# The low part of du formed by TensorE and copied by ScalarE, with new places for mean, correction and dt

## The chip, the cores and the metric

One Trainium2 chip, all 8 of its cores run the same program, each on its own part of the batch for all but the first layer. The metric is the device time in microseconds of the slowest core, from one execution; the median over runs is given. The kernel is written by hand in Bass: one instruction stream for each engine, with semaphores between them. TensorE is PE in the views (PEld its weight loads), VectorE DVE, ScalarE ACT, GpSimd POOL, SyncE (which only starts DMAs here) SP.

## The reference

Four layers follow one another on an input of 32 x 64 x 56 x 56:

```python
x = L0(x)   # two 3x3 convolutions with sign weights, batch norms over the whole batch, residual, relu
x = L1(x)   # layer norm over the channels, then a Mamba block on four chunks of 16 channels
x = L2(x)   # grouped 1x1, 3x3, 1x1 convolutions and a residual
x = L3(x)   # four directional scans over rows and columns, 9 taps wide
```

The change lies in L1, whose core is this (L = 3136 positions, 32 inner channels, 16 states):

```python
xi, z = split(x @ in_proj)
u = silu(causal_conv(xi, 4 taps) + conv_b)
dt, B, C = split(u @ x_proj)
delta = softplus(dt @ dt_proj + dt_b)
h = h * exp(delta * A) + (delta * u) * B      # for each position, channel and state
y = (h * C).sum(states) + u * D
out = x + (y * silu(z)) @ out_proj
```

"du" below is delta * u.

## The kernel before

Every core runs L0's convolutions for all pairs of images, since the batch norm needs the statistics of the whole batch, keeps its own 4 images, and then runs L1 to L3 on them. Two barriers separate the convolutions from one another and from the tile stage.

**The tile stage** is 28 tiles (`TILES` = 4 images x 7 stretches) of 448 positions. A tile has 16 units (`UN`), one for each group of 8 channel rows by 16 states, on 128 partitions. In unit j of a tile the engines do this:

- TensorE spreads du from its 128 rows to the rows of a unit (`spread_du`, L676 and L677): it multiplies a selection matrix with du's high part and with its low part, and adds both in PSUM. It runs 3 units ahead. The units 3, 7, 11 and 15 (`POOLED`) get du by DMA instead.
- ScalarE makes the decay exp(delta * A) (`decay`, L689, L686), 2 units ahead.
- VectorE multiplies du with B (`drive`, L699), one unit ahead, and scans over the positions (`scan`, L727, L725). It writes scan after scan in one order.
- GpSimd multiplies the states of two units with C (`times_c`, L736), and du with B for the pooled units (`pool_drive`, L705); TensorE sums over the states (`sum_states`, L747, the fourth sum called `last3` in unit 0 of the next tile).

**Tasks at fixed places.** Beside that, each engine does the work of later and earlier tiles at the places in the tables `PE_AT`, `ACT_AT`, `DVE_AT`, `POOL_AT` and `SP_AT`, whose keys are units; inside a unit the list order holds. For TensorE these are the convolution taps of u (L476), z (L486), dt (L490), B and C (`bc0`, `bc1`, L498), the layer norm's mean `lnc` (L501) and variance `lnv` (L504), the correction `over` (L494 and L496), the output's projection (L766, L767), the products of L2 (`conv0` to `conv5`, L799, L805) and steps of L3's first scan (`step0`, `step1`, L951, from tile 6 on). The layer norm's tasks fall in the even tiles 0 to 22, its `ln_sum` on VectorE (L551) in the odd ones 1 to 21.

**How du gets its two parts.** GpSimd makes du in `dlt[:, 1]` in unit 0 (`delta_times_u`, L618). The products take fp32r operands, so ScalarE rounds du to fp32r in unit 5 (`high_part`, L624), and VectorE subtracts that from du (`low_part`, L628, semaphore `split`). TensorE waits for `split` when it reaches unit 0 of the tile that du belongs to, at its own unit 13.

**How delta is made.** TensorE's dt goes to PSUM; ScalarE takes |x|, relu(x) and exp(-|x|) from it (L519, L521, L523), then in `log_one_plus` ("dt2", L582 to L585) the logarithm's two terms; TensorE adds both with the matrix `unit` (`over`), VectorE finishes in `log_sum` (L604, semaphore `d_log`) and GpSimd adds relu and log to delta (L610).

**Two banks for all tasks.** The tasks u, z, dt, bc0, bc1, lnc, lnv and over write to two PSUM banks in turn: the bank is the task's number in `ORDER`, even or odd, and `wait_bank` makes TensorE wait until the reader of the task before the last is done with its bank. That reader is ScalarE for all but `over`, whose reader is VectorE's `log_sum`.

**Row steps.** VectorE adds a row of L3 in units 6 and 9 (L971), the gate of the tile before is in unit 2 (`gate`, L755), which waits for `last3`.

Of the kernel before, what the change touches and what calls it, by code (L numbers as in the profile page):

```python
# [20 lines left out]
P = 128  # L21
# [18 lines left out]
         6: ["bc0"], 7: ["step1"], 8: ["sum0"], 9: ["lnc"], 10: ["conv0", "conv1", "conv2"],  # L40
         11: ["conv3", "conv4", "sum1"], 12: ["bc1", "over"], 13: ["lnv"], 15: ["conv5", "sum2"]}
ACT_AT = {5: ["high", "silu", "u", "z", "exp", "evacuate"], 6: ["relu"], 8: ["bc0"], 9: ["dt"],
          10: ["line0", "dt2"], 11: ["lnc"], 12: ["shift"], 14: ["bc1", "lnv"], 15: ["line1", "convolved"]}
DVE_AT = {2: ["gate"], 5: ["low"], 6: ["row0"], 9: ["row1"], 14: ["log"],
# [12 lines left out]
def at(table, first, left_out, tile, j):  # L57

    names = list(table.get(j, ()))
    if tile:  # L60
# [9 lines left out]
         if n[:2] in ("bc", "ln", "z", "dt") or n in ("tap0", "over")]  # L70
# [21 lines left out]
def build(nc, x_pairs, x_own, pack_a, pack_c, pack_r, pack_d, pack_s, out):  # L92
# [22 lines left out]
    with ExitStack() as ctx:  # L115
# [12 lines left out]
        wdt = sb(ctx, "wdt", [P, P])  # L128
        nega = sb(ctx, "nega", [P, UN])
# [284 lines left out]
        def numbered(name, tile):  # L414

            if name in ("u", "z", "dt", "over"):
                return tile + 2 if tile + 2 < TILES else None
            if name in BC:
                return tile + 1 if tile + 1 < TILES else None
            return STARTED.get(tile - 1)  # L420
# [36 lines left out]
        def wait_bank(pe, task):  # L457

            if PLACE[task] < 2:
                return  # L460
            name, n = ORDER[PLACE[task] - 2]
            if name in BC:
                since(pe, "bc_ready", n * 2 + int(name[2:]) + 1)
            else:
                since(pe, {"lnc": "centred", "lnv": "var_copied", "z": "sz_ready", "u": "u_ready", "dt": "d_relu", "over": "d_log"}[name], n + 1)
# [15 lines left out]
        def pe_task(pe, name, n):  # L481
# [6 lines left out]
            elif name == "dt":  # L488
                pe.wait_ge(S["u_ready"], n + 1)
                mm = pe.matmul(out_, wdt[:, :], u[:, n % 4, :], start=True, stop=True)  # L490
            elif name == "over":
# [120 lines left out]
        def delta_times_u(g, n):  # L612
# [5 lines left out]
            g.tensor_tensor(dlt[:, 1, :], dlt[:, 0, :], u[:, n % 4, :], ALU.mult).then_inc(S["delta_u"], 1)  # L618

# [577 lines left out]
        def _(a):  # L1197
# [64 lines left out]
            for tile in range(TILES):  # L1262
                for j in range(UN):
# [3 lines left out]
                    for name in at(ACT_AT, ACT_FIRST, ("high",), tile, j):  # L1267
# [3 lines left out]
                        elif name == "exp":  # L1271
                            if tile + 2 < TILES:
                                a.preload_act_table_set("natural_log_exp_and_others")  # L1273
                        elif name == "shift_first":
# [43 lines left out]
        def _(v):  # L1318
# [9 lines left out]
            for s in range(2):  # L1328
                for k in range(4):
                    v.tensor_tensor(wtap[:, s, k, :], wrs("conv_in", s, P), wrs("taps", k, P), ALU.mult)  # L1330
            mix_copy(v)
# [238 lines left out]
```

## Time and profile before

| | us |
|---|---|
| three runs | 1583.8, 1611.85, 1547.66 |
| their median | 1583.8 |
| the profiled execution | 1549.5 |
| its span on the slowest core | 1547.5 (the eight: 1538.1 to 1547.5) |
| mean granted clock of TensorE on the eight | 0.993 to 0.999 |

The page is made from the profiled execution. It gives each engine's busy time, the busy share in 40 slices of the span (a digit is tenths), and the costliest groups of instructions by line. The tile stage is the stretch in which all of TensorE, VectorE, ScalarE and GpSimd are busy, from about 610 us to 1330 us after the start; before it are the two convolutions, after it the rest of L3.

### The profile page before, as it was taken

The page shows a single profiled execution, that of the slowest core. Times are in us where ns is not written, and L with a number is a line of the kernel's source. Part 1 is how long each engine was busy: PE and PEld are TensorE (multiplying, and loading weights), DVE is VectorE, ACT ScalarE, POOL GpSimd, SP SyncE. Part 2 cuts the span into 40 slices and gives each one's busy share as a digit, 9 for nine tenths or more (in the row PEclk, how much of TensorE's full clock was granted, in tenths as well). Part 3 has the DMA queues.
Part 4 walks back from the last instruction along what each step waited for, and adds up shares of the span by engine and source line. Part 5 has one row for each costly group of instructions (what it writes and reads, how often), then busy time and mean ns, then how long its engine had stood idle before and what let it go on. Part 6 is the DMA issues. An engine that isn't in the chain of part 4 may idle for free.

```text
span 1547.5 us, 35060 instructions; the slowest of 8 cores (1538.1 to 1547.5 us)
## 1 busy us (share of the span) xinstructions
PE 1489.9 (96%) x13990; PEld 1177.6 (76%) x13990; DVE 1193.2 (77%) x1911; ACT 761.6 (49%) x1344; POOL 635.7 (41%) x411
## 2 busy tenths in 40 slices
PE   8999999999999998889999999999999998999999
PEld 8999999999999995334545555555555554899999
DVE  6777777776555556899999999999999999433444
ACT  0000000244343325877878887778877785244322
POOL 0000000000000000879988899889899888300000
PEclk9999999999999999999999999999999999999999
DMA  6755545245223212888777878787768788000001
GB/s 191 248 192 186 202 173 187 92 120 156 100 84 100 89 45 56 211 216 211 212 202 204 227 195 219 189 232 199 214 190 224 195 234 213 3 4 5 5 38 54
DMA packets 123347, 236.59 MB, mean 153 GB/s; under 512 B 26544, under 2 KB 109872, under 8 KB 123184
## 3 DMA queue, kind: packets, MB, share of 16 engines
q1 hardware_dynamic: 118288, 207.73, 48.9%
q10 hardware_dynamic: 4896, 26.62, 4.3%
q8 instruction: 110, 1.80, 0.5%
q14 instruction: 53, 0.43, 0.1%
HBM read 190.95 MB, written 43.35 MB: 151 GB/s over the span
## 4 chain that ended last, share of the span: by engine, by line
PE 53%; PEld 14%; DVE 13%; issue 9%; ACT 8%; DMA 2%; POOL 1%; PEldq 0%; SPq 0%; DVEq 0%; ACTq 0%; POOLq 0%
PE ps L282 21%; PE ps L951 14%; PEld ps L282 14%; DVE ps L699 5%; DVE da L727 3%; PE ps L799 3%; PE ps L747 3%; PE ps L476 2%; PE ps L676 2%; PE ps L677 2%; DVE da L725 1%; ACT da L689 1%; PE ps L498 1%; PE ps L501 1%; ACT L1273 1%
## 5 line engine op out<-in xcount | busy, mean ns | idle before, releaser
L282 PE MATMUL ps<-xparts,signs 128*128 128x392 f32 x3072 | 569.0, 347 | 6.6 <-ACT signs L1201 3.8
L282 PEld LDWEIGHTS ps<-xparts,signs 128*128 128x128 f32 x3072 | 567.4, 189 | 8.2 <-ACT signs L1201 4.3
L736 POOL TENSOR_TENSOR room<-da,bsp 128x896 f32<-128x896 f32 x224 | 442.1, 1977 | 64.2 <-DVE da L725 51.9
L727 DVE TENSOR_TENSOR_SCAN da<-da,ps 128x449 f32<-128x449 f32 (+1 forms) x336 | 355.7, 1073 | 3.2 <-ACT da L689 3.2
L1404 POOL MEMSET seld<- 128x2048 f32 x1 | 1.8, 1816 | 588.2 <-DVEq L193 588.2
L326 DVE BATCH_NORM_STATS2 stats<-ps 128x6 f32<-128x392 f32 x256 | 145.0, 567 | 103.2 <-PE ps L282 103.2
L689 ACT ACTIVATE da<-da,nega 128x448 f32<-128x448 f32 x336 | 210.5, 660 | 3.1 <-DMA da<-delta_copy 2.5
L699 DVE TENSOR_TENSOR ps<-ps,bsp 128x448 f32<-128x448 f32 x336 | 204.6, 609 | 5.3 <-PE ps L677 5.1
L676 PE MATMUL ps<-parts,seld 128*128 128x448 f32 x336 | 191.9, 571 | 9.7 <-DVE da L727 9.2
L971 DVE SCALAR_TENSOR_TENSOR pv<-ps,R 128x56 f32<-128x56 f32 (+1 forms) x394 | 95.5, 242 | 131.9 <-PE ps L951 128.7
L951 PE MATMUL ps<-pv,early 128*64 128x56 f32 x6600 | 193.5, 220 | 0.7 <-ACT pv L1001 0.6
L951 PEld LDWEIGHTS ps<-pv,early 128*64 128x64 f32 x6600 | 193.0, 138 | 1.2 <-ACT pv L1001 0.9
L1232 ACT ACTIVATE xpad<-yin,bn 64x1568 f32<-64x1568 f32 x60 | 102.1, 1702 | 151.0 <-DVE xparts L306 124.7
L676 PEld LDWEIGHTS ps<-parts,seld 128*128 128x128 f32 x336 | 63.2, 188 | 98.6 <-issue 58.0
L325 DVE COPY yout<-ps 128x392 f32<-128x392 f32 x144 | 81.3, 564 | 71.9 <-PE ps L282 68.0
L1213 ACT ACTIVATE nega<-wc 128x16 f32<-128x16 f32 x1 | 0.2, 216 | 263.4 <-DVE yout L325 263.4
L705 POOL TENSOR_TENSOR da<-da,bsp 128x448 f32<-128x448 f32 x112 | 123.2, 1100 | 0.0
L677 PE MATMUL ps<-parts,seld 128*128 128x448 f32 x336 | 122.8, 365 | 0.0
L725 DVE TENSOR_TENSOR_SCAN da<-ps,da 128x449 f32<-128x449 f32 (+1 forms) x112 | 120.7, 1078 | 0.0
L686 ACT ACTIVATE ps<-dsp,nega 128x448 f32<-128x448 f32 x112 | 70.9, 633 | 100.5 <-DVE da L725 100.4
L747 PE MATMUL ps<-room,wc 128*32 128x448 f32 x896 | 116.4, 554 | 1.4 <-POOL room L736 1.3
L306 DVE TENSOR_TENSOR xparts<-xpad,xparts 128x1682 fp32r<-128x1682 f32 x62 | 117.4, 1894 | 0.0
(142 smaller groups left out, 1577.3 us busy)
## 6 DMA issues: line engine op xcount, KB each, us to landing
da<-delta_copy SPq DMA_DIRECT2D x336, 224.0 KB, 5.0
xpad<-in_x_pairs SPq DMA_DIRECT2D x31, 841.0 KB, 5.3
da<-delta_u_copy SPq DMA_DIRECT2D x112, 224.0 KB, 4.8
dsp<-delta_copy SPq DMA_DIRECT2D x112, 224.0 KB, 4.6
y_pairs<-yout ACTq DMA_DIRECT2D x30, 784.0 KB, 5.2
yin<-y_pairs SPq DMA_DIRECT2D x30, 784.0 KB, 4.4
delta_copy<-dlt SPq DMA_DIRECT2D x28, 224.0 KB, 1.9
delta_u_copy<-dlt SPq DMA_DIRECT2D x28, 224.0 KB, 5.6
```

Source lines behind the costliest of these rows:

```text
L282: mm = pe.matmul(ps[:, b * QT + q, 0:QN], signs[:, layer, kx * 2 + ab, :], xparts[:, b, part, q * QR + ab:q * QR + ab + QR, kx:kx + W], st ...
L326: v.bn_stats(stats[:, n * QT + q, :], ps[:, b * QT + q, 0:QN]).then_inc(s["psum_free"], 1)
L676: pe.matmul(drives(j % 4), seld[:, j, :], parts[:, n % 2, 0, :], start=True, stop=False)
L677: pe.matmul(drives(j % 4), seld[:, j, :], parts[:, n % 2, 1, :], start=False, stop=True).then_inc(S["du_spread"], 1)
L689: a.activation(elements(j, 1, n), elements(j, 1, n), ACT.Exp, scale=nega[:, j:j + 1])\
L699: v.tensor_tensor(du, du, bsp[:, n % 2, 0, :], ALU.mult).then_inc(S["dbu_done"], 1)
L705: g.tensor_tensor(elements(j, 1, n), elements(j, 1, n), bsp[:, n % 2, 0:1, :], ALU.mult)\
L725: v.tensor_tensor_scan(a, d, a, 0.0, ALU.mult, ALU.add).then_inc(S["scan_done"], 1)
L727: v.tensor_tensor_scan(a, a, d, start, ALU.mult, ALU.add).then_inc(S["scan_done"], 1)
L736: g.tensor_tensor(prod[:, j % 8:j % 8 + 2, :], elements(j, 2, n), bsp[:, n % 2, 1:2, :].to_broadcast([P, 2, T]), ALU.mult).then_inc(S["pro ...
L747: mm = pe.matmul(ps[DI * grp:DI * (grp + 1), Y_BANK, 0:T], wcs("reduce_n", b, DI), prod[:, (b * GR + grp) % 8, :], start=False, stop=(b == 3))
L951: mm = pe.matmul(scan_bank(m, images)[half], scan_weights(d, s)[:, half], pv[:, (m - 1) % 4, images, s:s + HALF], start=(s == 0), stop=(s ...
```

## The change

`low` becomes a task of TensorE in unit 9 of a tile, for the tile after it: the product of `unit` and du, and, added in the same bank, the product of a new matrix `minus` (the negative of `unit`, made once in fp32r by VectorE during the setup) and du's high part. ScalarE copies the difference from the bank to `parts` in unit 10, and increments `split`. VectorE's `low` goes, but in tile 0 (`DVE_FIRST`), and the one ahead of the tiles stays too. `low` is one more member of the bank order.

The mean `lnc` goes from the start of unit 9 to the end of unit 10 on TensorE, the correction `over` from the end of unit 12 to unit 11 ahead of `sum1`, and on ScalarE dt goes from unit 9 to unit 8 and bc0 from 8 to 9.

```diff
@@ -37,11 +37,11 @@
 
 
 PE_AT = {0: ["tap0", "tap1", "last3"], 1: ["tap2"], 2: ["tap3"], 3: ["z", "step0"], 4: ["project"], 5: ["dt"],
-         6: ["bc0"], 7: ["step1"], 8: ["sum0"], 9: ["lnc"], 10: ["conv0", "conv1", "conv2"],
-         11: ["conv3", "conv4", "sum1"], 12: ["bc1", "over"], 13: ["lnv"], 15: ["conv5", "sum2"]}
-ACT_AT = {5: ["high", "silu", "u", "z", "exp", "evacuate"], 6: ["relu"], 8: ["bc0"], 9: ["dt"],
-          10: ["line0", "dt2"], 11: ["lnc"], 12: ["shift"], 14: ["bc1", "lnv"], 15: ["line1", "convolved"]}
-DVE_AT = {2: ["gate"], 5: ["low"], 6: ["row0"], 9: ["row1"], 14: ["log"],
+         6: ["bc0"], 7: ["step1"], 8: ["sum0"], 9: ["low"], 10: ["conv0", "conv1", "conv2", "lnc"],
+         11: ["conv3", "conv4", "over", "sum1"], 12: ["bc1"], 13: ["lnv"], 15: ["conv5", "sum2"]}
+ACT_AT = {5: ["high", "silu", "u", "z", "exp", "evacuate"], 6: ["relu"], 8: ["dt"], 9: ["bc0"],
+          10: ["line0", "low", "dt2"], 11: ["lnc"], 12: ["shift"], 14: ["bc1", "lnv"], 15: ["line1", "convolved"]}
+DVE_AT = {2: ["gate"], 6: ["row0"], 9: ["row1"], 14: ["log"],
           15: ["ln_sum"]}
 POOL_AT = {0: ["delta_u"], 3: ["times_rstd"], 14: ["delta"]}
 SP_AT = {1: ["copy"], 8: ["copy_u"], 5: ["ln_load"], 14: ["weights"]}
@@ -67,7 +67,7 @@
 POOLED = (3, 7, 11, 15)
 
 TASKS = [{"tap0": "u"}.get(n, n) for j in range(16) for n in PE_AT.get(j, ())
-         if n[:2] in ("bc", "ln", "z", "dt") or n in ("tap0", "over")]
+         if n[:2] in ("bc", "ln", "z", "dt") or n in ("tap0", "over", "low")]
 TASKS_FIRST = [n for name in TASKS for n in ((name, "over_first") if name == "z" else (name,))]
 
 
@@ -126,6 +126,7 @@
         wc = sb(ctx, "wc", [P, ncc])
         wtap = sb(ctx, "wtap", [P, 2, 4, P])
         wdt = sb(ctx, "wdt", [P, P])
+        minus = sb(ctx, "minus", [P, P], F32R)
         nega = sb(ctx, "nega", [P, UN])
         lw = sb(ctx, "lw", [P, 6, P])
         bt = sb(ctx, "bt", [P, 16])
@@ -415,7 +416,9 @@
 
             if name in ("u", "z", "dt", "over"):
                 return tile + 2 if tile + 2 < TILES else None
-            if name in BC:
+            if name == "low" and tile == 0:
+                return None
+            if name in BC or name == "low":
                 return tile + 1 if tile + 1 < TILES else None
             return STARTED.get(tile - 1)
 
@@ -462,7 +465,7 @@
             if name in BC:
                 since(pe, "bc_ready", n * 2 + int(name[2:]) + 1)
             else:
-                since(pe, {"lnc": "centred", "lnv": "var_copied", "z": "sz_ready", "u": "u_ready", "dt": "d_relu", "over": "d_log"}[name], n + 1)
+                since(pe, {"lnc": "centred", "lnv": "var_copied", "z": "sz_ready", "u": "u_ready", "dt": "d_relu", "over": "d_log", "low": "split"}[name], n + 1)
 
         def tmp_bank(task):
             return ps[:, TMP_BANK + PLACE[task] % 2, 0:T]
@@ -488,6 +491,12 @@
             elif name == "dt":
                 pe.wait_ge(S["u_ready"], n + 1)
                 mm = pe.matmul(out_, wdt[:, :], u[:, n % 4, :], start=True, stop=True)
+            elif name == "low":
+
+                pe.wait_ge(S["delta_u"], n + 1)
+                pe.matmul(out_, wcs("unit", 0, P), dlt[:, 1, :], start=True, stop=False)
+                pe.wait_ge(S["high"], n + 1)
+                mm = pe.matmul(out_, minus[:, :], parts[:, n % 2, 0, :], start=False, stop=True)
             elif name == "over":
 
                 pe.wait_ge(S["d_ln"], n + 1)
@@ -616,6 +625,11 @@
             g.wait_ge(S["u_ready"], n + 1)
             g.wait_ge(S["delta"], n + 1)
             g.tensor_tensor(dlt[:, 1, :], dlt[:, 0, :], u[:, n % 4, :], ALU.mult).then_inc(S["delta_u"], 1)
+
+        def low_copy(a, n):
+
+            a.wait_ge(S["tmp_done"], PLACE[("low", n)] + 1)
+            a.copy(parts[:, n % 2, 1, :], tmp_bank(("low", n))).then_inc(S["split"], 1)
 
         def high_part(a, n):
 
@@ -1271,6 +1285,9 @@
                         elif name == "exp":
                             if tile + 2 < TILES:
                                 a.preload_act_table_set("natural_log_exp_and_others")
+                        elif name == "low":
+                            if tile and tile + 1 < TILES:
+                                low_copy(a, tile + 1)
                         elif name == "shift_first":
                             ln_shift(a, 1)
                         elif name == "dt_first":
@@ -1328,6 +1345,7 @@
             for s in range(2):
                 for k in range(4):
                     v.tensor_tensor(wtap[:, s, k, :], wrs("conv_in", s, P), wrs("taps", k, P), ALU.mult)
+            v.tensor_scalar(minus[:, :], wcs("unit", 0, P), -1.0, None, ALU.mult)
             mix_copy(v)
             v.wait_ge(S["wdt_mm"], 1)
             v.tensor_copy(wdt[:, :], ps[:, 7, 0:P]).then_inc(S["ready"], 1)
```

## Rows read from the trace of the kernel before

**Rows 1.** The page: busy us by engine; group L736 (busy, mean ns, idle before).
```profile
PE 1489.9 (96%) x13990; PEld 1177.6 (76%) x13990; DVE 1193.2 (77%) x1911; ACT 761.6 (49%) x1344; POOL 635.7 (41%) x411
...
L736 POOL TENSOR_TENSOR room<-da,bsp 128x896 f32<-128x896 f32 x224 | 442.1, 1977 | 64.2 <-DVE da L725 51.9
```

**Rows 2.** Windows: busy us of each engine, clock, DMA; tiles 1-5, 6-21, 22-25.
```profile
650.86:779.53 128.67, 115.02 (x499) 58.15 (x498) 125.81 (x160) 99.10 (x174) 116.23 (x75) 0.99 0.82 209
779.53:1185.85 406.32, 395.26 (x2234) 227.57 (x2233) 395.63 (x536) 326.31 (x595) 363.97 (x234) 1.00 0.78 210
1185.85:1284.12 98.27, 96.42 (x561) 56.05 (x560) 96.85 (x133) 78.14 (x142) 85.89 (x58) 1.00 0.83 215
```

**Rows 3.** Order in time, VectorE, an LN tile: start, us, what [idle before].
```profile
936.65 0.90 DVE L628 TENSOR_TENSOR parts<-dlt,parts 128x448 fp32r<-128x448 f32 x1
937.47 1.08 DVE L727 TENSOR_TENSOR_SCAN da<-da,ps 128x449 f32<-128x449 f32 x1
...
951.06 0.62 DVE L604 SCALAR_TENSOR_TENSOR ds<-ps,dexp 128x448 f32<-128x448 f32 x1 [1.12 <-PE ps L496]
```

**Rows 4.** Source view of L628 (ns: min/median/max), then what L604 waited for.
```profile
L628 DVE TENSOR_TENSOR parts<-dlt,parts x28: 592/785/3537, 610.7 to 1289.2; 128x448 fp32r<-128x448 f32 x28
...
  PE ps L496: 15.5, 12
```

**Rows 5.** Order in time, TensorE, an odd tile from cut to cut.
```profile
805.07 0.47 PE L676 MATMUL ps<-parts,seld 128*128 128x448 f32 x1
...
820.80 1.02 PE L498 MATMUL ps<-u,wc 128*128 128x448 f32 x2
821.66 0.92 PE L494 MATMUL ps<-dln,wc 128*128 128x448 f32 x2
822.41 0.92 PE L496 MATMUL ps<-dw,wc 128*128 128x448 f32 x2
...
823.37 0.37 PE L677 MATMUL ps<-parts,seld 128*128 128x448 f32 x1
823.57 0.36 PE L676 MATMUL ps<-parts,seld 128*128 128x448 f32 x1
...
827.82 0.96 PE L747 MATMUL ps<-room,wc 128*32 128x448 f32 x8
828.71 0.47 PE L676 MATMUL ps<-parts,seld 128*128 128x448 f32 x1
```

**Rows 6.** Order in time, TensorE, an LN tile from cut to cut.
```profile
930.52 0.47 PE L676 MATMUL ps<-parts,seld 128*128 128x448 f32 x1
...
937.04 0.99 PE L490 MATMUL ps<-u,wdt 128*128 128x448 f32 x2 [0.21 <-ACT u L513]
...
942.79 0.37 PE L677 MATMUL ps<-parts,seld 128*128 128x448 f32 x1
943.95 1.02 PE L501 MATMUL ps<-early,wc 128*128 128x448 f32 x2 [0.80 <-ACT drelu L521]
...
951.26 0.91 PE L504 MATMUL ps<-xsq,wc 128*128 128x448 f32 x2
...
957.16 0.47 PE L676 MATMUL ps<-parts,seld 128*128 128x448 f32 x1
```

**Rows 7.** Order in time, ScalarE, the same LN tile.
```profile
941.75 0.54 ACT L527 COPY bsp<-ps 128x448 f32<-128x448 f32 x1
...
942.75 0.63 ACT L519 ACTIVATE dabs<-ps,wc 128x448 f32<-128x448 f32 x1
943.26 0.64 ACT L521 ACTIVATE drelu<-ps,wc 128x448 f32<-128x448 f32 x1
...
944.98 0.59 ACT L582 ACTIVATE dln<-dexp 128x448 f32<-128x448 f32 x1
...
946.07 0.58 ACT L585 ACTIVATE dw<-dw 128x448 f32<-128x448 f32 x1
```

**Rows 8.** Order in time, GpSimd, beside the L628 of group 3.
```profile
937.02 2.50 POOL L736 TENSOR_TENSOR room<-da,bsp 128x896 f32<-128x896 f32 x1
```

## The prediction

> **What bounds the kernel now.** I read the page first: over the whole span TensorE is busy 96%, VectorE 77% [rows 1]. These are means over stages with different limits, and the change touches the tile stage alone, so everything below is about its 28 tiles. The windows by stretch come next. In tiles 6 to 21 (406.32 us for 16 tiles, 25.40 each) both TensorE (395.26 busy) and VectorE (395.63) are busy 97% at granted clock 1.00, which is the 2.4 GHz level [rows 2]. Two engines that are both nearly full is the whole difficulty: which of them would be the limit if the other had less to do?
>
> VectorE's order in time answers for one side. The scans and drives follow one another without a gap, and in a tile that also has the normalisation's mean and variance (even tiles, "LN tiles") it stands still 1.12 us before L604, the log's sum, for TensorE's L496 [rows 3]. By the source view this wait comes 12 times, 15.5 us in total, one of them in tile 0 [rows 4].
>
> For TensorE busy time says little, since its ends are modelled; I take distances between starts. Cut TensorE's tiles at the first L676 after last3. In an odd tile from 805.07 to 828.71 it takes 23.64 us with starts that follow one another at a regular pitch [rows 5]. In the LN tile from 930.52 to 957.16 it takes 26.64 us, of which it waits 0.2 before L490 (for u) and, from 942.99 (L677 at 942.79 and its pitch of 0.20) to 943.95, 0.96 before L501, for ScalarE's drelu [rows 5, 6]. Its own work is then 25.5 in an LN tile. So of a pair of tiles that lasts 50.8 us (406.32 / 8), TensorE needs 49.1 for itself and VectorE 50.8 less about 1.1 of waiting, 49.7. TensorE's slack is 1.7 us a pair, 0.8 a tile. VectorE sets the pace by a hair, and in LN tiles it already waits for TensorE.
>
> **The change part by part.**
> *VectorE loses `low`.* Tiles 1 to 26 drop one L628 each. It costs 0.82 us in the sequence (936.65 to 937.47, 0.08 less than its duration of 0.90) [rows 3]; the median duration is 0.785, the longest 3.54 [rows 4]. 25 x 0.7 + 3.46 = 21 us of VectorE's own time. The `low` of tile 0 stays.
> *TensorE gains `low`,* 26 tasks: a 32-bit product of `unit` with the du tile, which is two instructions, the same form as L494, whose pitch to L496 is 0.75 (821.66 to 822.41), and one fp32r product of the form of L677, pitch 0.20 (823.37 to 823.57) [rows 5]. That is 0.95 a task, 24.7 in all. The trace does not show this pair. Its lower bound is nothing, where it fits in a wait that TensorE has anyway; the upper one is its durations not overlapped with what follows, 0.92 + 0.37 = 1.29 [rows 5], 9 us more over 26 tasks. I take 0.95, since weight loads are hidden in exactly these neighbours.
> *ScalarE gains a copy* out of PSUM, the form of L527: 0.54 us, pitch 0.42 [rows 7]. ScalarE is busy 326 of 406 us [rows 2], and waits elsewhere for VectorE's scans; cover of 5 us a tile. Were the cover gone, it would be 11 us. Behind the copy in ScalarE's order stand dt's logs (L582 to L585, to 946.65) and the decay of unit 13. TensorE's `over` waits for L585, but between `low` and `over` it has unit 10 and half of unit 11 to issue, more than 2 us against the copy's 0.42 and the logs' 1.67 (944.98 to 946.65) [rows 7]. Free.
> *The moves.* ScalarE does dt before bc0 and before the decay of unit 11. In the trace bc0's copy and that decay take 941.75 to 942.75, and drelu ends at 943.90 [rows 7]; without them ahead it ends near 942.9. TensorE reaches the unit at 942.99. So the 0.96 us wait for drelu goes, and the new `low`, which now has the bank that waits for drelu, fits in its place. The correction (`over`) goes ahead of sum1 and bc1, some 1.7 us earlier on TensorE (0.89 for a sum, L747 at 827.82 to 828.71, and 0.86 for bc1, L498 at 820.80 to 821.66 [rows 5]), so the 1.12 us that VectorE waits for L496 shrinks. The mean's product lies at the end of unit 10, behind bc0's bank. No DMA, no SyncE or GpSimd step is moved.
> *New bank waits.* The banks alternate, and `low` shifts who waits for whom. In LN tiles the variance's product (`lnv`, unit 13) now waits for d_log, which VectorE makes only at unit 14. Behind it on TensorE stand the next spreads. It is harmless while VectorE is not behind. `lnv` began at 951.26, 20.7 us after the tile's cut [rows 6]; less 1.2 of waits and plus 0.95 it comes at 20.5. `over` ends ahead of it by one spread (0.4), a sum and bc1 (1.75), at 18.3, L604 takes 0.6, so d_log is there at 19 and the margin is about 1.5 us.
>
> **The sum.** Tiles 6 to 21: VectorE's pair falls from 49.7 to about 48.3, TensorE's rises from 49.1 to 49.1 + 1.9 = 51.0. TensorE takes the lead, and 51.0 against 50.8 is +0.2 a pair, +1.6 for eight. Tiles 22 to 25 (98.27 us now [rows 2]): one LN tile, 26.45, and three of 24.6: 100.2, +1.9. Tile 26 has no taps, VectorE leads: -0.5. Tiles 1 to 5 have no row steps, TensorE is busy 115.02 of 128.67 us [rows 2] and 5 x 0.95 fits; here VectorE's saving counts: 3.46 + 4 x 0.7, and two waits of 1.3 (15.5 / 12), together 8.9; I take 8, as TensorE may give back the second wait only in part. Sum: -8 + 1.6 + 1.9 - 0.5 = -5. The profiled execution took 1549.5 us (its span 1547.5), which gives 1544.5, a ratio of 0.997.
>
> The three runs shown have a median of 1583.8, 2.2% above the profiled execution, and reach from 1547.66 to 1611.85. The same ratio makes 1579 of the median; that is the number I give, and the range has to cover that spread too.
>
> **A rule weighed.** The matmul row of the page is busy 97% in the stage, while weight loads take 227.57 of 406.32 us, 56% [rows 2]. The Trainium skill (Perfetto Trace Analysis, Identifying the Most-Contended Engine) says that TensorE's matmul busy share does not measure headroom and that the weight-load share should be looked at, and that the engine of highest occupancy be relieved first. By it TensorE has room and VectorE is the limit; that would give the first rival's sum. The pitches of rows 5 speak against it: what is pipelined is not idle there.
>
> A second one: `low` has both inputs in SBUF, and beside it GpSimd's L736 takes 2.50 us (937.02) against a mean of 1.98 [rows 1, 8]. The Trainium skill (GPSIMD Engine Reference, Specifications) says that GpSimd contends with VectorE instructions of two SBUF inputs; this row agrees, and by it GpSimd gets back up to 0.4 a tile. GpSimd does not lead in my sum, so this changes nothing in it.
>
> **Rivals.**
> *1. TensorE has room after all, VectorE stays the limit.* All of 21 us is gained, and 11 of the 12 waits for L496, 14 us [rows 4]. 1549.5 - 35 = 1514.5 at the very best, more likely half of it, 1532. For it: VectorE's 395.63 of 406.32 us and its gapless order [rows 2, 3]. Against it: 23.64 + 0.95 = 24.6 is TensorE's own in an odd tile, and 26.45 in an LN tile. Chance 0.13.
> *2. TensorE leads and keeps its waits.* The waits for u and for ScalarE, 1.2 us a pair, remain or come back at `low` or `lnc` for 10 pairs, +12, and at last3 TensorE waits for GpSimd's products as it does in some odd tiles, up to 0.8 a pair, +8: 1544.5 + 20 = 1564.5. For it: ScalarE works in one piece from u to L585 with no gap [rows 7]. Against it: as VectorE gets ahead, ScalarE's and GpSimd's starts come earlier. Chance 0.18.
> *3. Slower: `lnv` waits for VectorE's log.* If VectorE is as far behind TensorE as the spreads allow (unit 13 needs only scan 12), VectorE has a drive, two scans and the log ahead of it, 0.5 + 1.0 + 1.0 + 0.5 = 3.0 us, less one spread of 0.4: 2.6 us in each of 12 LN tiles, 31 us: 1575, slower by 1.7%. It begins to cost when TensorE arrives more than 1.5 us earlier against VectorE than I reckon. Against it: VectorE has 48.3 us of work in a pair of 51.0, so it will be waiting there, not late. Chance 0.08.
> *Forecast:* TensorE takes the lead and the change gives back what it gains: 0.58, its own range 1540 to 1553 on the profiled execution's scale. Rest (something not seen, either sign): 0.03.
>
> **Chances and range.** About 2% is what a measurement of this kernel can tell from no change. Of rival 1 only the top reaches 2% faster: 0.04. Of rivals 2 and 3 a sum of both, and the rest, reach 2% slower: 0.07. Within 2%: 0.89. On the profiled scale the cases reach from 1532 to 1575. The median can fall anywhere in the spread of the runs shown, whose low end is 1548 and high end 1612: 1539 to 1614.
>
> **What would show it.** Right: TensorE's odd tile 24.6 us from cut to cut and the LN tile 26.3 to 26.5 with no wait before `low`; VectorE with 1 to 3 us of waiting a pair, at the gate (L755), L604 or the drives, for TensorE; L628 twice only; the first five tiles shorter by 8 us and the rest not. Wrong: VectorE still gapless and tiles of 24.5 us (rival 1); waits of TensorE before `low`, `lnc` or last3 (rival 2) or before the variance's product for VectorE's L604 (rival 3); `low` with a pitch other than 0.95; exp or delta arriving late at the scans.

## The result and the profile after

The changed kernel takes 1553.72 us (median of 8 runs, 1552.37 to 1555.98). The ratio to the kernel before, timed in turn with it, is 1.0031 with a 95% interval of 1.0020 to 1.0042. Within 2%, as forecast, but to the other side: the sum said 5 us less, it became some 5 us more. The median of all eight runs of the kernel before is 1550.34 us, not the 1583.8 of the first three; in some executions of any version the cores of one die show a lower granted clock and the time is longer, two of those three were such, and the ratios here are made without them.

From the page after: the busy times and the group of the drives (a drive is VectorE's product of du and B, see above).

```profile
PE 1508.6 (97%) x14068; PEld 1193.1 (77%) x14068; DVE 1178.1 (76%) x1886; ACT 776.4 (50%) x1370; POOL 626.8 (40%) x411
...
L713 DVE TENSOR_TENSOR ps<-ps,bsp 128x448 f32<-128x448 f32 x336 | 205.6, 612 | 27.6 <-PE ps L691 26.8
```

VectorE's busy time fell by 15 us and TensorE's rose by 19 against [rows 1], and the drive (L713, L699 before) now waits 26.8 us for TensorE's spreads. The windows by stretch, on the slowest core: tiles 1 to 5, 6 to 21 and 22 to 25 (length first, then the busy time of TensorE, its weight loads, VectorE, ScalarE and GpSimd, the granted clock, DMA).

```profile
651.74:776.44 124.70, 116.88 (x514) 60.60 (x514) 120.16 (x153) 101.66 (x179) 113.24 (x73) 1.00 0.80 216
776.44:1188.10 411.66, 407.57 (x2282) 236.88 (x2280) 388.27 (x519) 335.83 (x611) 357.91 (x233) 1.00 0.76 206
1188.10:1288.04 99.94, 99.31 (x573) 58.40 (x572) 95.17 (x129) 80.56 (x146) 84.66 (x58) 1.00 0.78 211
```

Against [rows 2] tiles 6 to 21 are 5.3 us longer (forecast +1.6) and tiles 22 to 25 1.7 longer (forecast +1.9). For tiles 1 to 5 core 0 had 128.67 before, of which 3 us are one L628 of 3.54. Core 7, the slowest now, had no such instruction; its window before:

```profile
648.18:773.88 125.70, 113.67 (x499) 57.84 (x498) 123.01 (x159) 99.21 (x174) 116.55 (x74) 1.00 0.82 213
```

So that core gained 1.0 us there (forecast 8); core 0 gained 4.0 (124.67 after) and its span went from 1547.5 to 1547.8. In the mean of the eight cores the span grew by 5.4 us.

VectorE in order of time after, an odd tile (gates at 904.75 and 930.68) and the first part of an LN tile: the two logs (L613), the drives of unit 16 behind them (L713 at 924.24 and 950.52), the norm's sum (L560), the gate (L769), and a scan that waited for ScalarE's decay.

```profile
922.51 0.59 DVE L613 SCALAR_TENSOR_TENSOR ds<-ps,dexp 128x448 f32<-128x448 f32 x1
924.24 0.63 DVE L713 TENSOR_TENSOR ps<-ps,bsp 128x448 f32<-128x448 f32 x1 [1.13 <-PE ps L691]
...
925.78 0.96 DVE L560 SCALAR_TENSOR_TENSOR early<-early,bn 128x448 f32<-128x448 f32 x1
...
930.68 0.59 DVE L769 TENSOR_TENSOR yg<-ps,sz 128x448 f32<-128x448 f32 x1
...
948.20 1.09 DVE L741 TENSOR_TENSOR_SCAN da<-da,ps 128x449 f32<-128x449 f32 x1 [0.33 <-ACT da L703]
949.20 0.60 DVE L613 SCALAR_TENSOR_TENSOR ds<-ps,dexp 128x448 f32<-128x448 f32 x1
950.52 0.63 DVE L713 TENSOR_TENSOR ps<-ps,bsp 128x448 f32<-128x448 f32 x1 [0.72 <-PE ps L691]
...
956.35 0.62 DVE L769 TENSOR_TENSOR yg<-ps,sz 128x448 f32<-128x448 f32 x1 [0.20 <-PE ps L761]
```

The wait has moved. Before it stood at the log (L604); now `over` comes in time, and VectorE stands still one instruction later, at the drive of unit 16, for the spread: 1.13 us in the odd tile, 0.72 in the LN tile. TensorE over the same two tiles, from cut to cut (a cut is the first L690 after last3):

```profile
904.61 0.47 PE L690 MATMUL ps<-parts,seld 128*128 128x448 f32 x1
...
916.64 0.91 PE L497 MATMUL ps<-dlt,wc 128*128 128x448 f32 x2
917.04 0.71 PE L499 MATMUL ps<-parts,minus 128*128 128x448 f32 x1
917.59 0.36 PE L690 MATMUL ps<-parts,seld 128*128 128x448 f32 x1
...
923.84 0.36 PE L691 MATMUL ps<-parts,seld 128*128 128x448 f32 x1
...
928.30 1.39 PE L761 MATMUL ps<-room,wc 128*32 128x448 f32 x8
929.61 0.47 PE L690 MATMUL ps<-parts,seld 128*128 128x448 f32 x1
...
936.13 0.99 PE L493 MATMUL ps<-u,wdt 128*128 128x448 f32 x2 [0.21 <-ACT u L522]
...
956.21 0.47 PE L690 MATMUL ps<-parts,seld 128*128 128x448 f32 x1
```

`low` costs 0.95 us on TensorE, 916.64 to 917.59, as reckoned. The odd tile takes 25.00 us (904.61 to 929.61), of which 0.42 is a wait for GpSimd's products in last3 (928.30 to 929.61 is 1.31, the four sums need 0.89 [rows 5]); 24.58 is its own, forecast 24.6. The LN tile takes 26.60 with 0.36 of waiting before L493 for u (936.13, where the spread ahead of it, at 935.57 with its pitch of 0.20, would have let it start at 935.77). Own work of a pair, by these readings: 50.8. In tiles 6 to 21 a pair takes 51.5 (411.66 / 8). Four of the eight pairs are like this one; in the other four the odd tile takes its own 24.6 with no wait for GpSimd, and the LN tile 26.7, with more of the waiting for u. The waits of VectorE and of TensorE over tiles 6 to 25 (us in total, times, longest):

```profile
DVE ps L713 <- PE ps L691: 18.8, 21, 1.2
DVE da L741 <- ACT da L703: 4.1, 15, 0.3
```

```profile
PE ps L493 <- ACT u L522: 3.2, 9, 1.1
PE ps L497 <- ACT drelu L530: 1.0, 1, 1.0
```

In tile 0 there is a wait that the kernel before does not have. TensorE reaches the variance's product (`lnv`, L513) and stands 2.26 us for VectorE's log (L613), which is the reader of its bank. On core 7, TensorE's instruction and then the stretch behind it, and the same stretch on core 3 (the number behind GpSimd's is the granted clock):

```profile
644.79 1.40 PE L513 MATMUL ps<-xsq,wc 128*128 128x448 f32 x2 [2.26 <-DVE ds L613]
```

```profile
644.80:648.60 3.80, 3.80 (x14) 1.79 (x14) 3.09 (x5) 2.34 (x5) 3.80 (x3) 0.56 0.70 184
```

```profile
644.80:648.60 3.80, 3.80 (x18) 1.75 (x18) 3.80 (x6) 2.84 (x6) 3.80 (x3) 1.00 0.67 185
```

All eight cores have the wait (2.26 to 2.27). On six of them, core 7 among these, the granted clock was at its lower level (1.2 GHz) for 3.4 us about the wait's end, and from the start of the log to the gate VectorE took 7.4 to 7.6 us; on cores 3 and 4, at 1.00, it took 6.13, and on every core before 6.04. So the wait itself cost 0.1 us and what came with the lower clock 1.3 to 1.5; in the mean of the eight cores tile 0 is 1.2 longer.

### The profile page after: what moved, and what is told of

Its sections match the earlier page's. It is cut to its first block, busy times and chain, and to the rows that moved or that the text cites. A ratio compares the mean times of both kernels' runs of the same rounds, so it can differ in the third digit from the quotient of the medians.

```text
span 1551.0 us, 35243 instructions; the slowest of 8 cores (1547.2 to 1551.0 us)
## 1 busy us (share of the span) xinstructions
PE 1508.6 (97%) x14068; PEld 1193.1 (77%) x14068; DVE 1178.1 (76%) x1886; ACT 776.4 (50%) x1370; POOL 626.8 (40%) x411
## 4 chain that ended last, share of the span: by engine, by line
PE 62%; PEld 18%; issue 6%; DVE 6%; ACT 6%; DMA 0%; POOL 0%; PEldq 0%; DVEq 0%; ACTq 0%; SPq 0%; POOLq 0%
PEld ps L283 18%; PE ps L283 18%; PE ps L965 16%; PE ps L761 4%; PE ps L813 4%; PE ps L690 3%; PE ps L479 3%; PE ps L691 3%; PE ps L507 2%; DVE ps L713 2%; PE ps L497 1%; PE ps L758 1%; ACT L1284 1%; PE ps L505 1%; PE ps L503 1%
## 5 line engine op out<-in xcount | busy, mean ns | idle before, releaser
L750 POOL TENSOR_TENSOR room<-da,bsp 128x896 f32<-128x896 f32 x224 | 437.6, 1957 | 86.5 <-DVE da L739 36.4
L713 DVE TENSOR_TENSOR ps<-ps,bsp 128x448 f32<-128x448 f32 x336 | 205.6, 612 | 27.6 <-PE ps L691 26.8
L690 PE MATMUL ps<-parts,seld 128*128 128x448 f32 x336 | 190.4, 567 | 6.0 <-DVE da L741 5.6
L690 PEld LDWEIGHTS ps<-parts,seld 128*128 128x128 f32 x336 | 63.6, 189 | 95.8 <-issue 54.5
L719 POOL TENSOR_TENSOR da<-da,bsp 128x448 f32<-128x448 f32 x112 | 118.9, 1061 | 0.0
L761 PE MATMUL ps<-room,wc 128*32 128x448 f32 x896 | 112.8, 553 | 0.7 <-POOL room L750 0.7
```

The costliest lines, as they stand in the source:

```text
L690: pe.matmul(drives(j % 4), seld[:, j, :], parts[:, n % 2, 0, :], start=True, stop=False)
L713: v.tensor_tensor(du, du, bsp[:, n % 2, 0, :], ALU.mult).then_inc(S["dbu_done"], 1)
L719: g.tensor_tensor(elements(j, 1, n), elements(j, 1, n), bsp[:, n % 2, 0:1, :], ALU.mult)\
L750: g.tensor_tensor(prod[:, j % 8:j % 8 + 2, :], elements(j, 2, n), bsp[:, n % 2, 1:2, :].to_broadcast([P, 2, T]), ALU.mult).then_inc(S["pro ...
L761: mm = pe.matmul(ps[DI * grp:DI * (grp + 1), Y_BANK, 0:T], wcs("reduce_n", b, DI), prod[:, (b * GR + grp) % 8, :], start=False, stop=(b == 3))
```

## The experiments

Three theories. **L**: one loop through all engines sets the length, TensorE's own order being its longest part; VectorE's delay at the gate delays ScalarE's u and GpSimd's products, for which TensorE waits. **S**: ScalarE's chain of decays has become VectorE's limit. **W**: as L, but a late gate costs nothing. And the one that the prediction rests on, that VectorE's time counts in tiles 1 to 5 and set the pace elsewhere. All edits are against the kernel before or the changed one, as said.

**The places alone** (before, only the tables changed):

```diff
-... 9: ["lnc"], 10: ["conv0", "conv1", "conv2"], 11: ["conv3", "conv4", "sum1"], 12: ["bc1", "over"]
+... 10: ["conv0", "conv1", "conv2", "lnc"], 11: ["conv3", "conv4", "over", "sum1"], 12: ["bc1"]
-ACT_AT ... 8: ["bc0"], 9: ["dt"]
+ACT_AT ... 8: ["dt"], 9: ["bc0"]
```

> The change's new places alone: mean, correction, dt and bc0 as in the changed kernel, while VectorE still makes the low part in unit 5. Theory L (one loop through all engines: TensorE's order up to the spread of unit 16 holds VectorE, whose lateness at the gate holds ScalarE's u and GpSimd's products, which hold TensorE): the 0.96 us wait for drelu is gone and nothing is added, so each of the 12 tiles with the norm loses 0.9 to 1.1 us, about 12 us: 1537 to 1540, ratio 0.992 to 0.994. Theory S (ScalarE's chain of decays sets VectorE's pace): the places only reorder ScalarE, ratio 0.998 to 1.002.

Measured: 1542.84 us, ratio 0.9947 (0.9932 to 0.9961). Tiles 6 to 21 and what VectorE waits for:

```profile
777.14:1177.08 399.94, 395.43 (x2234) 226.99 (x2233) 395.18 (x536) 328.13 (x595) 363.43 (x233) 1.00 0.77 213
```

```profile
DVE ps L699 <- PE ps L677: 2.9, 9, 0.4
DVE yg L755 <- PE ps L747: 2.2, 9, 0.3
```

399.94 against 406.32 [rows 2]. The places are a gain of 8 us by themselves, less than L's 12. VectorE is now so near to its own limit (it waits 5 us in 20 tiles) that it caps the rest: with its low part taken out as well (the run of the places without any low part) tiles 6 to 21 take 397.40. And tile 0 has the new wait before `lnv` here too, 2.27 us. So the change is a gain of 8 and a loss of 13, and the part called `low` is the loss.

**The low part alone** (the changed kernel with the tables' other entries as before):

```diff
-9: ["low"], 10: ["conv0", "conv1", "conv2", "lnc"], 11: ["conv3", "conv4", "over", "sum1"], 12: ["bc1"]
+9: ["low", "lnc"], 10: ["conv0", "conv1", "conv2"], 11: ["conv3", "conv4", "sum1"], 12: ["bc1", "over"]
-8: ["dt"], 9: ["bc0"]
+8: ["bc0"], 9: ["dt"]
```

> TensorE's low task and ScalarE's copy with every other task at its place of before (low ahead of the mean in unit 9, dt behind bc0 on ScalarE): the other half of the change alone. Theory L: the wait for drelu stays in front of it and 0.8 to 0.95 us more lie on TensorE's path in each of 26 tiles, while VectorE's time is worth 5 us at most: 1549.5 + 21 - 5 = 1565, range 1562 to 1571, ratio 1.008 to 1.014; together with the places' -8 this gives the changed kernel's time or a little over. If VectorE's 21 us counted in full: 1549.

Measured: 1566.84 us, ratio 1.0126 (1.0112 to 1.0141), as L had it. Tiles 6 to 21, and the waits over tiles 6 to 25: VectorE at the log, TensorE at `low` for drelu (before, 8.0 us of this wait stood at the mean's product).

```profile
779.04:1200.80 421.76, 410.64 (x2282) 237.29 (x2280) 386.29 (x520) 335.59 (x611) 358.41 (x233) 1.00 0.73 202
```

```profile
DVE ds L613 <- PE ps L505: 27.8, 20, 1.5
...
PE ps L497 <- ACT drelu L530: 8.8, 11, 2.0
```

Effects in us of about 1549: places -8, low +20, both +5. They add up to +12, so 7 are saved together. Of these 3.7 lie in tiles 6 to 21 (-6.4 and +15.4 there, both +5.3); the run of the places without any low part takes them apart.

**VectorE's low part left out** (before):

```diff
-DVE_AT = {2: ["gate"], 5: ["low"], 6: ["row0"], ...
+DVE_AT = {2: ["gate"], 6: ["row0"], ...
-pe.wait_ge(S["split"], n + 1)
+pe.wait_ge(S["high" if n > 1 else "split"], n + 1)
-since(g, "split", n)
+since(g, "high" if n > 2 else "split", n)
```

> The kernel before with VectorE's low part left out from tile 1 on (a stale low part is used), no place moved, nothing added to TensorE or ScalarE: what VectorE's time alone is worth. If VectorE set the pace, 21 us would go, ratio 0.986. Theory L: tiles with the norm keep their length to 0.2 us, since there VectorE waits for TensorE anyway; odd tiles lose 0.5 to 0.8 less the wait for the decay of unit 8 that takes its place; 6 to 9 us in all, ratio 0.994 to 0.996. Theory S: the wait for the decay of unit 8 takes nearly all, 0 to 3 us, ratio 0.998 to 1.0.

Measured: 1546.21 us, ratio 0.9966 (0.9942 to 0.9991). All of VectorE's 21 us taken away bring 5, with an interval from 1.4 to 9 (in the two traces the mean span of the eight cores differs by 2.2). Tiles 1 to 5 and 6 to 21:

```profile
648.80:779.06 130.26, 115.99 (x499) 60.06 (x498) 124.18 (x154) 99.47 (x174) 114.49 (x74) 0.97 0.80 206
779.06:1184.93 405.87, 394.71 (x2234) 228.93 (x2233) 386.79 (x519) 326.31 (x595) 358.28 (x233) 1.00 0.78 210
```

```profile
DVE ds L604 <- PE ps L496: 14.6, 18, 1.5
```

405.87 against 406.32: half a microsecond in 16 tiles. Four other cores are like this one, on three it is 404.1, so at most 2.2 us of the 12 that VectorE spends on low parts there. VectorE's busy time fell by 8.8 us and its idle time rose by 8.4, with waits for L496 in the odd tiles too (18 times in tiles 6 to 25, where before had 9). Tiles 1 to 5 did not gain either: 130.26 on this core and no core under 125.9, where before had 125.6 to 129.9. L is off as well, in that it gave 0.5 to 0.8 us to each odd tile and 6 to 9 to the whole. This is the run that decides: before the change VectorE did not set the pace in the steady tiles, although its order in time had no gap there but the wait at the log.

**A cheaper task on TensorE** (the changed kernel):

```diff
-pe.matmul(out_, wcs("unit", 0, P), dlt[:, 1, :], start=True, stop=False)
 pe.wait_ge(S["high"], n + 1)
+pe.matmul(out_, minus[:, :], parts[:, n % 2, 0, :], start=True, stop=False)
```

> The changed kernel, but TensorE's low task is two fp32r products (minus times the high part, twice) in place of one 32-bit and one fp32r product: 0.4 us of TensorE in place of 0.95. The low part is then not du's remainder; all else is as in the changed kernel. Theory L: 26 x 0.55 = 14 us less TensorE, of which VectorE's and ScalarE's own waits give back some: 10 to 14 us under the changed kernel, 1540 to 1544, ratio 0.993 to 0.997. Theory S: TensorE's time is no part of the pace, within 2 us of the changed kernel, ratio 1.002 to 1.004.

The low part is then not du's remainder. Measured: 1543.49 us, ratio 0.9951 (0.9931 to 0.9970): 10 us less (12 by the ratios) for 14 us less of TensorE. S falls, which had no change. Tiles 6 to 21:

```profile
775.83:1180.22 404.39, 400.25 (x2266) 233.22 (x2265) 387.43 (x519) 335.71 (x611) 358.27 (x233) 1.00 0.80 210
```

**The low part on both engines** (the changed kernel; the copy is left out, VectorE's low is back at unit 5, GpSimd waits for TensorE's task before it makes the next du):

```diff
-DVE_AT = {2: ["gate"], 6: ["row0"], ...
+DVE_AT = {2: ["gate"], 5: ["low"], 6: ["row0"], ...
-a.wait_ge(S["tmp_done"], PLACE[("low", n)] + 1)
-a.copy(parts[:, n % 2, 1, :], tmp_bank(("low", n))).then_inc(S["split"], 1)
+pass
```

> TensorE forms the low part as in the changed kernel and nobody reads it, while VectorE makes the one that is used in unit 5, as before; no copy on ScalarE. All that the change takes from VectorE is put back, all that it gives to TensorE stays. Theory L: with TensorE so loaded VectorE's low part falls into waits (0.7 before the gate's and the decays' and 1.1 before the drive of unit 16): within 3 us of the changed kernel, 1552 to 1557, ratio 1.002 to 1.006. If VectorE's time were what the change saves: 5 us or more over it, up to 1574, ratio up to 1.016.

Measured: ratio 1.0038 (1.0023 to 1.0053) against the changed kernel's 1.0031. Putting back what VectorE was relieved of costs some 1 us, less than the intervals can tell. Tiles 6 to 21 on core 4, 411.59 against 411.66:

```profile
774.60:1186.19 411.59, 407.63 (x2282) 236.89 (x2281) 395.78 (x536) 328.00 (x595) 363.77 (x234) 1.00 0.79 207
```

**No copy on ScalarE** (the changed kernel; TensorE still forms the low part, a stale one is used; the engines that waited for the copy wait for TensorE's task or for du's high part):

```diff
-a.wait_ge(S["tmp_done"], PLACE[("low", n)] + 1)
-a.copy(parts[:, n % 2, 1, :], tmp_bank(("low", n))).then_inc(S["split"], 1)
+pass
```

> The changed kernel without ScalarE's copy of the low part (TensorE still forms it, nobody reads it, a stale one is used): what the copy costs. Theory L: VectorE waits 0.42 us less for the decay of unit 14, and then stands so much longer before the drive of unit 16: within 1.5 us of the changed kernel, ratio 1.002 to 1.004. Theory S (ScalarE's chain is what takes VectorE's gain): 26 x 0.42 = 11 us less, 1543, ratio 0.996.

Measured: 1552.42 us, ratio 1.0035 (1.0022 to 1.0048). The copy is free within the noise, as the prediction had it, and S falls again.

**bc1 a unit later** (the changed kernel):

```diff
-12: ["bc1"], 13: ["lnv"]
+13: ["bc1", "lnv"]
```

> The changed kernel with bc1 one unit later on TensorE (behind the spread of unit 16 and ahead of the variance's product). TensorE's work is the same, only the spread for which VectorE stands still comes 0.85 us earlier. Theory L: VectorE's wait before the drive of unit 16 shrinks by up to 0.85 in every tile, the gate, ScalarE's u and GpSimd's products come earlier, and TensorE's two waits of 0.8 a pair go: 8 to 10 us under the changed kernel, 1544 to 1546, ratio 0.996 to 0.998. If TensorE's own work were all that counts (no loop): within 1 us of the changed kernel, ratio 1.003. Theory S: also unchanged.

Measured: 1550.43 us, ratio 1.0010 (0.9988 to 1.0032), 3 us under the changed kernel in place of L's 8 to 10. The two intervals overlap, but tiles 6 to 21 took 409.1 to 409.2 us on all eight cores, 2.5 less than after the change. The wait before the drives halved, and the gate's grew:

```profile
DVE ps L713 <- PE ps L691: 9.5, 29, 0.4
DVE yg L769 <- PE ps L761: 5.3, 10, 0.6
```

VectorE reached the gate earlier and stood there for last3, whose place TensorE's own work fixes.

**The norm's sum a unit earlier, behind the log** (the changed kernel):

```diff
-14: ["log"], 15: ["ln_sum"]
+14: ["log", "ln_sum"]
```

> The changed kernel with one VectorE task, the norm's sum of the odd tiles, one unit earlier: behind the log in unit 14, ahead of the drive of unit 16 for whose spread VectorE stands still 1.1 us, in place of behind scan 15. No work is added or taken from any engine. Theory L (loop): the sum falls into that wait, VectorE reaches scan 15 and the gate 0.9 us earlier in 11 odd tiles, and TensorE's waits for GpSimd at the last sum (0.4 a pair) and for u in the next tile (0.4 to 0.5) go: 6 to 9 us under the changed kernel, 1545 to 1548, ratio 0.997 to 0.999. Theory W (TensorE's own work and the waits inside its second half set the length, VectorE's late gate costs nothing): within 1.5 us of the changed kernel, ratio 1.002 to 1.004.

Measured: 1555.76 us, ratio 1.0051 (1.0038 to 1.0064), a miss that says nothing of L, since the premise failed. VectorE's sum and GpSimd's product at the same time:

```profile
923.14 2.61 DVE L559 SCALAR_TENSOR_TENSOR early<-early,bn 128x448 f32<-128x448 f32 x1
```

```profile
923.17 2.11 POOL L749 TENSOR_TENSOR room<-da,bsp 128x896 f32<-128x896 f32 x1 [1.13 <-PE ps L760]
```

The sum, 0.66 us when free, lasted 2.61, until 0.5 us after the product's end: it was held. The gate came later, not earlier.

**The norm's sum ahead of the log** (the changed kernel), where GpSimd stands still:

```diff
-14: ["log"], 15: ["ln_sum"]
+14: ["ln_sum", "log"]
```

> The changed kernel with the norm's sum on VectorE in unit 14 ahead of the log, not behind it as in the run with the sum in unit 14, where it started with one of GpSimd's long products and lasted 2.61 us. At 922.5 us of the changed kernel's trace GpSimd stands still for 1.1 us, so the sum should last 0.66 (0.57 in sequence) and end before the spread of unit 16. Theory L (VectorE's late gate costs TensorE its waits for GpSimd, 0.4, and for u, 0.4, in a pair): 4 to 9 us under the changed kernel, 1545 to 1550, ratio 0.997 to 1.0. Theory W (VectorE's late gate costs nothing): within 1.5 us, ratio 1.002 to 1.004.

Measured: 1550.65 us, ratio 1.0007 (0.9998 to 1.0016): 4 us under the changed kernel. Tiles 6 to 21, the sum's group there, and TensorE's wait for u in tiles 6 to 25:

```profile
778.16:1183.85 405.69, 403.78 (x2281) 236.73 (x2280) 387.15 (x520) 335.87 (x611) 354.89 (x233) 1.00 0.79 209
```

```profile
L559 DVE SCALAR_TENSOR_TENSOR early<-early,bn 128x448 f32<-128x448 f32 x8 | 5.3, 660 | 0.0
```

```profile
PE ps L492 <- ACT u L521: 0.9, 1, 0.9
```

405.69 against 411.66, 6.0 us less with no work taken away (VectorE is busy 1.1 us less, since no sum is held there), and TensorE's wait for u is there once in place of 9 times. That is L against W: the late gate did cost TensorE 0.75 us a pair. The pair is 50.7 now, TensorE's own work to 0.1. Tiles 1 to 5 give 2.8 us back (127.5 for 124.7), since there two of the sums were held for 2.2 us.

**The places without any low part:**

> The new places with VectorE's low part left out from tile 1 on (a stale one is used) and none on TensorE: the most that any other home for the low part could bring. With the places TensorE's LN wait for drelu is gone, so VectorE leads by little. If VectorE's 21 us were now all worth something: 1521, ratio 0.981. Theory L: TensorE needs 49.0 us a pair for itself plus its waits for u and GpSimd of about 0.5, against 50.0 measured with the low part: 0.5 to 1 us a pair, 4 to 8 us in all and some in the first tiles, 1533 to 1539, ratio 0.988 to 0.992.

Its edit is that of the places and that of the run without low together. Only two runs can be used, 1535.71 and 1536.20 us, inside L's 1533 to 1539, and there is no ratio. By these no home for the low part, however cheap, brings more than some 7 us over the places (4 by the mean span of the eight cores in the two traces). Tiles 6 to 21:

```profile
778.13:1175.53 397.40, 393.56 (x2234) 227.75 (x2233) 386.60 (x519) 328.45 (x595) 358.27 (x233) 1.00 0.82 214
```

Now each half can be read at the old places and at the new, in these 16 tiles. TensorE's task with the copy, against no low part at all: 405.87 to 421.76 at the old places, +15.9; 397.40 to 411.66 at the new, +14.3. Its time is 16 x 0.95 = 15.2, so it lies on the path in full or nearly so. VectorE's low part against none: 0.5 at the old places, 2.5 at the new. (The means over the eight cores give 15.8, 14.2, 1.4 and 3.0.) The new places make the one cheaper and the other's removal worth more, by 1.6 and 2.0 us, and that is what the two halves save together in these tiles.

**The places, bc1 later and the sum ahead of the log,** the attempt at a better kernel:

> The new places alone, and in addition bc1 one unit later on TensorE and the norm's sum ahead of the log on VectorE. In the run of the places alone VectorE waits 0.3 to 0.5 before the drive of unit 16 and as much before the gate in tiles with the norm, and the norm's sum is 0.37 us longer than it need be in half of the odd tiles. Theory L: 0.4 a tile with the norm and 0.2 an odd one, 5 to 7 us under the places alone, 1533 to 1538, ratio 0.989 to 0.992. Theory W: the places' own 0.993 to 0.996.

Measured: 1547.95 us, ratio 0.9999 (0.9989 to 1.0010), 8 us above the places alone. The norm's sum by group, tiles 6 to 24:

```profile
L550 DVE SCALAR_TENSOR_TENSOR early<-early,bn 128x448 f32<-128x448 f32 x8 | 14.1, 1757 | 0.0
```

1.76 us in place of 0.84 in the run of the places, 7 us over 8 tiles, and tiles 6 to 21 are 7.5 longer (407.8 for 400.4 in the mean of the cores): with another order around it the sum meets GpSimd's product again. A miss of L and of W alike. Whether the later bc1 alone would have gained is not shown. The places alone stay the best version that computes the same: 0.5% under the kernel before and 0.8% under the changed one.

## Why the prediction was wrong, step by step

The terms of the sum and what was measured, in us:

| tiles | forecast | core 0 | core 7 | mean of eight cores |
|---|---|---|---|---|
| 0 (from the log to the gate) | 0 | +1.6 | +1.6 | +1.2 |
| 1 to 5 | -8 | -4.0 | -1.0 | -2.9 |
| 6 to 21 | +1.6 | +5.3 | +5.1 | +5.1 |
| 22 to 25 | +1.9 | +1.7 | +1.7 | +1.7 |
| 26 and 27 | -0.5 | -0.5 | -0.5 | -0.35 |

The step that failed is the first one, that VectorE's time was worth having: as the pacemaker of the steady tiles, and with 8 us in tiles 1 to 5. That the time stayed within 2% says little for the sum, whose largest term was 5 us off: every term is small against 1549 us.

**What bounds the kernel.** "VectorE sets the pace by a hair" failed, and most of the rest follows from it. By the prediction's own figures neither engine filled the pair of 50.8 us: VectorE's 49.7 lacked 1.1, TensorE's 49.1 lacked 1.7. The slack was not free: it was made of waits (0.2 for u, 0.96 for drelu [rows 6], and in half of the odd tiles 0.8 for GpSimd) that TensorE kept when VectorE had less to do. TensorE's work and those waits made the pair. Leaving out all of VectorE's low parts moved tiles 6 to 21 by 0.5 us, and by 2.2 at most.

**VectorE's saving in tiles 1 to 5, -8.** Measured -1.0 on core 7 and -4.0 on core 0, most of the latter its one L628 of 3.54. That long instruction was the luck of the core: four of the eight had it, a fifth had a norm's sum of 5.31 instead, and the other three took 125.6 to 125.7 us before. So 1.0 is what the change brings there. The ordinary low parts and the two waits of 1.3 hardly came back: in their place VectorE waited for the decay of unit 8, for that of unit 14 and at the drive of unit 16, here in tile 2 after the change:

```profile
684.55 1.09 DVE L741 TENSOR_TENSOR_SCAN da<-da,ps 128x448 f32<-128x448 f32 x1 [0.34 <-ACT da L703]
...
693.39 1.08 DVE L741 TENSOR_TENSOR_SCAN da<-da,ps 128x448 f32<-128x448 f32 x1 [0.33 <-ACT da L703]
...
695.65 0.63 DVE L713 TENSOR_TENSOR ps<-ps,bsp 128x448 f32<-128x448 f32 x1 [0.66 <-PE ps L691]
```

Nor did the 5 x 0.95 of TensorE's `low` fit in free room. TensorE waited for drelu ahead of it in each of the five tiles, odd ones too, where before it did so in the two LN tiles alone (3.0 us):

```profile
PE ps L497 <- ACT drelu L530: 3.1, 5, 1.0
```

**The moves.** That the drelu wait goes held in the steady tiles (L497 waits once in tiles 6 to 25). That VectorE's wait for L496 "shrinks" was true and worth nothing: `over` went ahead of sum1 and bc1, but the spread of unit 16 stands behind the same three, and VectorE needs it right after the log. An LN tile lost 0.8 to 1.0 us of TensorE's wait, gained 0.95 of work, and kept its length: 25.67 us from gate to gate (930.68 to 956.35), where one before had 25.71 (931.58 to 957.29).

**TensorE's `low`, 0.95.** Held to the last digit, and so did 24.6 for the odd tile. The cheap task (10 of 14 us) and the pairs of runs with and without it in tiles 6 to 21 (+15.9 and +14.3 for 15.2) show it on the path in full or nearly so.

**+0.2 a pair in tiles 6 to 21.** Measured +0.65 (5.3 over 8 pairs). The sum compared TensorE's own work with a pair that held waits, as if none would be left. 0.36 for u and, in every second pair, 0.42 for GpSimd were left, because VectorE, waiting 1.1 us at the drive of unit 16 and then doing the norm's sum, reached the gate 1.07 us after last3 (930.68 against 929.61). That is the second rival's mechanism at about a third of its price (0.65 a pair for up to 2.0), and the run with the sum ahead of the log removed it.

**Tiles 22 to 25 and 26, the copy.** +1.7 for +1.9, -0.5 for -0.5, and the copy free.

**Tile 0 and the bank wait of `lnv`.** The sum has no term for tile 0, and there the third rival's mechanism occurred: 2.26 us of waiting for the log, of the 2.6 that it gave. In tile 0 VectorE still makes the low part, TensorE has no `low`, and VectorE works without a gap up to the log, behind TensorE: that is the rival's condition. It cost up to 1.5 us, most of it on the cores whose granted clock fell. In all later LN tiles `lnv` did not wait for the log, as the prediction had it. The places bring this wait: it is there in the run of the places alone, and not in that of the low part alone.

**The rule weighed.** The Trainium skill (Perfetto Trace Analysis, Identifying the Most-Contended Engine) would have TensorE's room judged by its weight loads. In this trace they are busy 58% after (236.88 of 411.66 us) with TensorE's pair at its own work plus 0.65, so here the measurement stands against the rule: the pitches, not that share, told the room. But the pitches were put to half their use: they gave the work and not what the waits were tied to.

## What to carry to other kernels

An engine whose records have no gap is not thereby the limit: it may just be about as long as the loop through the others, and then taking work off it buys mostly waits. Cheap proof: leave its work out on the chip, before finding it another home. When a product on the path is moved ahead of others, look at what the waiting engine needs next: if that stands behind the same work, nothing is gained. And when a new order ties a bank to another reader, look at the first tile too, where the engines stand to one another in another way than later. And a change made of two parts should be timed by halves; here one half was a gain of 8 us hidden under a loss of 13.

## What the runs showed of the hardware

A VectorE instruction with two inputs in SBUF can stand through several instructions of GpSimd. In the run without low, the norm's sum on VectorE, and GpSimd's instructions at that time:

```profile
719.58 5.30 DVE L551 SCALAR_TENSOR_TENSOR early<-early,bn 128x448 f32<-128x448 f32 x1
```

```profile
719.04 1.13 POOL L610 TENSOR_TENSOR dlt<-drelu,ds 128x448 f32<-128x448 f32 x1
720.14 2.07 POOL L736 TENSOR_TENSOR room<-da,bsp 128x896 f32<-128x896 f32 x1
722.18 1.12 POOL L705 TENSOR_TENSOR da<-da,bsp 128x448 f32<-128x448 f32 x1
723.27 1.12 POOL L618 TENSOR_TENSOR dlt<-dlt,u 128x448 f32<-128x448 f32 x1
```

5.30 us for an instruction of 0.66: it ended at 724.88, half a microsecond after the fourth of GpSimd's, which follow one another with no gap. The L628 of 3.54 [rows 4] stood through three of GpSimd's in the same way. The Trainium skill (SBUF — State Buffer, Summary: rules for kernel authors) says that when VectorE has two SBUF inputs and GpSimd's operation reads SBUF, the one issued second is blocked until the first has finished. The 2.61 us of the run with the sum behind the log agree; the 5.30 and the 3.54 go beyond, as the held instruction did not get its turn between two of GpSimd's. Why it did not is not shown. Which instructions meet differs from core to core within one execution: four of eight cores had the long L628 before. So moving a VectorE instruction by one place can cost it 1 to 2 us in every second tile, and this decided two of the eleven runs.

TensorE's granted clock can fall to its lower level about a single wait. The stretch of 644.80 to 648.60 in tile 0, behind 2.26 us of standing still, has 0.56 on core 7 and 1.00 on core 3, with the same instructions and the same wait; six of the eight cores were like core 7, so the wait alone does not decide it. At the lower clock the same spreads took 0.57 us in place of 0.37.
